# A four-stage transformer block on one core: each engine's steps in another order, and the mask product of the scores as a step of its own

## The edit

Only orders and waits change; every instruction computes what it did. The mask product of the scores, one matmul into `mix_p`, is split from `scores` and stands further ahead, with a wait for `hm0` of the group before. In the loop, TensorE does both gate products before the first up product, the scores before the third up product, the transpose of y before the second batch's down product, and the transpose of n4 one step earlier. VectorE does `stats1` ahead of `n2_low`, both masked products early, `ffn_residual` between the second moments, and `wkv_residual` ahead of `shift4`. ScalarE and GpSimd do the high and low parts of the masked products earlier. Groups 0 and 1 and the tail get orders of their own in the same manner (shown for TensorE alone). Waits are added in `transform_down` and, for the groups written out, to the second gate product, and a few waits of one step swap places.

```diff
@@ -49,10 +49,10 @@
     wkv_pool="rstd ev2 den num y rstdn",
     wkv_act="norm0 norm1 e2_0 e2_1 e1_0 e1_1 norm0n norm1n",
     wkv_pe="nT yT",
-    ffn_pe="nT gate0 up0 gate1 up1 gate2 gate3 up2 up3 down",
-    ffn_act="hi tanh0 tanh1 tanh2 tanh3 hhi1 tanh6 tanh7 hhi0 tanh4 tanh5 hhi2 hhi3",
-    ffn_dve="lo z0 h0 z1 h1 z2 z3 h2 h3 x2",
-    ffn_pool="hlo1 hlo0 hlo2 hlo3",
+    ffn_pe="nT gate0 gate1 up0 up1 gate2 gate3 up2 up3 down",
+    ffn_act="hi tanh0 tanh1 tanh2 tanh3 hhi0 hhi1 tanh6 tanh7 tanh4 tanh5 hhi2 hhi3",
+    ffn_dve="lo z0 z1 h0 h1 z2 h2 z3 h3 x2",
+    ffn_pool="hlo0 hlo1 hlo2 hlo3",
     att_pe="nT scores pT pv",
     att_act="norm0 norm1 nT exp0 exp1 pT norm0n norm1n",
     att_dve="stats0 stats1 aggr0 aggr1 var shift rmax rsum coef x3_0 x3_1 stats0n stats1n "
@@ -60,7 +60,7 @@
     att_pool="rstd rstdn",
     moe_pe="nT logits h0 ohT h1 mask0 mask1",
     moe_act="hi exp hc0 ohT hc1 mhi0 mhi1",
-    moe_dve="lo lmax diff ranked rtop onehot rsum rinv coef hm1 hm0",
+    moe_dve="lo lmax diff ranked rtop onehot rsum rinv coef hm0 hm1",
     moe_pool="mlo0 mlo1",
     out_pe="y",
     out_dve="x4_0 x4_1",
...
@@ -395,8 +404,8 @@
             def wkv_quotient(g):
-                pool.wait_ge(S["wkv_dve"], after("wkv_dve", "rden1", g))
                 pool.wait_ge(S["wkv_pool"], after("wkv_pool", "num", g))
+                pool.wait_ge(S["wkv_dve"], after_all("wkv_dve", ["rden0", "rden1"], g))
                 nc.gpsimd.tensor_tensor(y_t[:, :], num[:, :], rden[:, :], ALU.mult)\
                     .then_inc(S["wkv_pool"], 1)
...
             with pool.Fori(2, GROUPS - 1) as i:
                 root1(i + 1)
+                mask_low(i - 2, 0)
                 root3(i - 1)
                 wkv_weighted(i + 1)
                 wkv_denominator(i + 1)
-                mask_low(i - 2, 0)
+                mask_low(i - 2, 1)
+                hidden_low(i, 0)
                 hidden_low(i, 1)
-                hidden_low(i, 0)
                 wkv_numerator(i + 1)
                 hidden_low(i, 2)
                 hidden_low(i, 3)
                 wkv_quotient(i + 1)
                 root4(i - 1)
-                mask_low(i - 2, 1)
                 root2(i + 1)
             root3(6)
...
@@ -812,22 +821,22 @@
                 n2_high(i)
                 choice_copy(i - 2)
                 ranks_copy(i - 2, 1)
+                mask_high(i - 2, 0)
+                norm1(i + 1)
                 tanh(i, 0)
-                norm1(i + 1)
                 tanh(i, 1)
                 exps2(i + 1)
                 exps1(i + 1)
-                mask_high(i - 2, 0)
                 norm3(i - 1)
+                mask_high(i - 2, 1)
+                hidden_high(i, 0)
                 hidden_high(i, 1)
+                queries(i - 1)
                 tanh(i, 3)
-                queries(i - 1)
-                hidden_high(i, 0)
-                mask_high(i - 2, 1)
                 tanh(i, 2)
                 probabilities(i - 1)
+                hidden_high(i, 2)
                 weights_copy(i - 1)
-                hidden_high(i, 2)
                 hidden_high(i, 3)
                 norm4(i - 1)
                 n4_high(i - 1)
...
@@ -1129,11 +1137,11 @@
             def product_h(g, p):
                 name, done = "ffn_dve", S["ffn_dve"]
+                if p >= 2:
+
+                    dve.wait_ge(S["ffn_pool"], after("ffn_pool", f"hlo{p - 2}", g))
+                dve.wait_ge(S["ffn_pe"], after("ffn_pe", f"up{p}", g))
                 dve.wait_ge(done, after(name, f"z{p}", g))
-                dve.wait_ge(S["ffn_pe"], after("ffn_pe", f"up{p}", g))
-                if p >= 2:
-
-                    dve.wait_ge(S["ffn_pool"], after("ffn_pool", f"hlo{p - 2}", g))
                 nc.vector.scalar_tensor_tensor(h_f[:, p % 2, :], z_g[:, p % 2, :], H_SCALE,
                                                up_p[p % 2][:, :], ALU.mult, ALU.mult).then_inc(done, 1)
...
             with dve.Fori(2, GROUPS - 1) as i:
+                stats1(i + 1)
                 n2_low(i)
-                stats1(i + 1)
                 aggr1(i + 1)
                 var1(i + 1)
+                masked(i - 2, 0)
+                shift1(i + 1)
+                masked(i - 2, 1)
                 stats3(i - 1)
-                shift1(i + 1)
                 aggr3(i - 1)
                 var3(i - 1)
-                masked(i - 2, 1)
                 product_z(i, 0)
                 shift3(i - 1)
+                product_z(i, 1)
                 product_h(i, 0)
-                masked(i - 2, 0)
-                product_z(i, 1)
+                wkv_scan_b(i + 1)
                 product_h(i, 1)
-                wkv_scan_b(i + 1)
                 wkv_values(i + 1)
                 wkv_scan_a(i + 1)
                 wkv_inverse(i + 1, 0)
                 largest_score(i - 1)
                 product_z(i, 2)
+                product_h(i, 2)
+                weights_inverse(i - 1)
                 product_z(i, 3)
-                weights_inverse(i - 1)
-                product_h(i, 2)
+                weights_factor(i - 1)
                 product_h(i, 3)
-                weights_factor(i - 1)
                 wkv_inverse(i + 1, 1)
                 attention_residual(i - 1)
                 stats4(i - 1)
                 aggr4(i - 1)
                 var4(i - 1)
+                wkv_residual(i + 1)
                 shift4(i - 1)
-                wkv_residual(i + 1)
                 stats2(i + 1)
                 aggr2(i + 1)
+                ffn_residual(i)
                 var2(i + 1)
                 n4_low(i - 1)
                 shift2(i + 1)
                 combine(i - 2)
                 largest_logit(i - 1)
                 pick(i - 1)
-                ffn_residual(i)
                 choice_factor(i - 1)
             n2_low(7)
+            masked(5, 0)
             stats3(6)
             aggr3(6)
+            product_z(7, 0)
+            masked(5, 1)
             var3(6)
-            masked(5, 0)
+            product_h(7, 0)
             shift3(6)
-            product_z(7, 0)
-            product_h(7, 0)
-            masked(5, 1)
             product_z(7, 1)
             product_h(7, 1)
             product_z(7, 2)
             product_h(7, 2)
             largest_score(6)
+            weights_inverse(6)
             product_z(7, 3)
+            weights_factor(6)
             product_h(7, 3)
-            weights_inverse(6)
-            weights_factor(6)
             attention_residual(6)
             stats4(6)
             aggr4(6)
...
@@ -1503,6 +1511,8 @@
             def transform_down(j):
                 pe.wait_ge(bfly_done, 4)
+                if j < 3:
+                    pe.wait_ge(prep_lo, 6 + j)
                 if j == 3:
                     pe.wait_ge(down_lo, 2)
                 m = 2 * j % (MI // 2)
@@ -1542,8 +1552,6 @@
                 o.then_inc(S["ffn_pe"], 1)
             def gate(g, p):
-                if p == 0:
-                    pe.wait_ge(S["ffn_dve"], after("ffn_dve", "lo", g))
                 if p < 2:
                     if isinstance(g, int) and g == 1:
                         if p == 0:
@@ -1551,6 +1559,8 @@
                     elif not isinstance(g, int) or g >= 2:
                         pe.wait_ge(S["moe_act"], after("moe_act", f"hc{p}", g - 2))
+                if p == 0 or isinstance(g, int) and p < 2:
+                    pe.wait_ge(S["ffn_dve"], after("ffn_dve", "lo", g))
                 inner_product(0, g, p)
             def up(g, p):
@@ -1614,15 +1624,19 @@
                     pe.wait_ge(S["moe_dve"], after("moe_dve", "hm1", g - 1))
                 to_channels(tp_b, n3).then_inc(S["att_pe"], 1)
-            def scores(g):
+            def score_masks(g):
                 if isinstance(g, int) and g == 0:
                     pe.wait_ge(small_ready, 3)
-                if isinstance(g, int) and g == GROUPS - 1:
+                elif isinstance(g, int) and g == GROUPS - 1:
                     pe.wait_ge(S["moe_dve"], after("moe_dve", "diff", g - 1))
-                pe.wait_ge(S["att_act"], after("att_act", "nT", g))
+                else:
+                    pe.wait_ge(S["moe_dve"], after("moe_dve", "hm0", g - 1))
                 nc.tensor.matmul(mix_p[:, 0:TW], ones_b[:, :], mask_b[:, bass.ds(g * TW, TW)],
                                  start=True, stop=False)
+
+            def scores(g):
+                pe.wait_ge(S["att_act"], after("att_act", "nT", g))
                 for b in range(GB):
                     for k in range(KH):
                         o = nc.tensor.matmul(mix_p[:, b * T:(b + 1) * T], n3T[:, k, b * T:(b + 1) * T],
...
             transform_down(0)
+            transform_down(1)
+            transform_down(2)
+            up(0, 3)
+            transform_down(3)
             up(0, 2)
-            gate(0, 3)
-            transform_down(1)
-            up(0, 3)
-            transform_down(2)
             y_transposed(1)
-            transform_down(3)
```

(239 more changed lines are left out.)

11 lines of the change are left out of this document (4 added, 7 removed), and 28 rows, old and new, of the table GROUP_STEPS.

## The program it belongs to

```python
x = x + tanh(g_xattn[0]) * wkv(time_decay, time_first, layernorm(x), ctx)   # recurrence over T
x = x + tanh(g_ffn[0])   * ffn(layernorm(x))        # Hadamard, gate/up to 1024, silu, Hadamard, down to 256
x = x + tanh(g_xattn[1]) * attend(layernorm(x), ctx, mask)                  # masked softmax(q ctx^T) ctx
x = x + tanh(g_ffn[1])   * experts(layernorm(x))    # argmax over 8 experts, rank-64 A and B
# x: 16 batches x 128 tokens x 256 channels, float32
```

## Baseline

| engine | busy, us | share of the span |
|---|---|---|
| TensorE matmul (PE) | 244.7 | 88% |
| VectorE (DVE) | 215.2 | 77% |
| ScalarE (ACT) | 157.9 | 57% |
| GpSimd (POOL) | 143.6 | 52% |

### Its profile

The page is one execution under the profiler, slowest core; times in us unless marked ns, Lnnn a source line. Parts: engine busy times, 40 slices in busy tenths (PEclk is TensorE's granted clock), DMA queues, the critical chain, the costliest instruction groups (busy, mean ns, idle before and its releaser), DMA issues.

```text
span 278.6 us, 6135 instructions
## 1 busy us (share of the span) xinstructions
PE 244.7 (88%) x2022; PEld 198.8 (71%) x2022; DVE 215.2 (77%) x543; ACT 157.9 (57%) x347; POOL 143.6 (52%) x141
## 2 busy tenths in 40 slices
PE   0599999777978999899999999999999989998663
PEld 0244765666757988798879887988798879887442
DVE  2787989657987997799878988898889886456541
ACT  2765586359444881578257825782578257526350
POOL 5369994653844396138713871387138714430402
PEclk9999999999997999999999999999999999999999
DMA  6999200000000000100000000000100010001000
GB/s 189 407 438 420 111 1 0 2 0 0 4 0 1 2 0 2 40 0 0 0 38 0 0 0 38 0 0 0 38 0 0 0 38 2 0 2 38 2 38 38
DMA packets 3345, 13.14 MB, mean 47 GB/s; under 512 B 634, under 2 KB 1018, under 8 KB 2563
## 3 DMA queue, kind: packets, MB, share of 16 engines
q1 hardware_dynamic: 3330, 12.96, 11.9%
HBM read 10.87 MB, written 2.10 MB: 47 GB/s over the span
## 4 chain that ended last, share of the span: by engine, by line
PE 36%; DVE 19%; POOL 16%; issue 12%; ACT 10%; DMA 3%; SPq 1%; DVEq 1%; POOLq 1%; ACTq 0%
PE gate_p L1448 15%; PE up_p L1448 8%; POOL h_h L455 5%; DVE rden L998 3%; DMA raw_gate<-w_gate_t 3%; ACT n L556 3%; PE down_p L1580 3%; POOL rstd L353 3%; POOL y_t L400 2%; DVE shift L912 2%; POOL num L393 2%; PE tp_b L1442 2%; PE gate_p L1498 2%; DVE st L883 2%; PE tp_a L1442 2%
## 5 line engine op out<-in xcount | busy, mean ns | idle before, releaser
L556 ACT ACTIVATE n<-x_all,shift,rstd 128x256 f32 (+1 forms) x64 | 35.0, 599 | 53.9 <-DVE shift L912 39.4
L353 POOL TENSOR_TENSOR rstd<-var,neg_half 128x2 f32<-128x2 f32 x32 | 22.4, 702 | 64.3 <-DVE var L900 59.7
L1448 PE MATMUL gate_p<-n2h,gate_h 128*128 128x256 f16 x384 | 46.2, 273 | 3.7 <-DVE n2h L1143 3.7
L1580 PE MATMUL down_p<-down_h,h_h 128*128 128x256 f16 x384 | 47.3, 273 | 1.9 <-DVE down_h L1097 1.6
L1448 PE MATMUL up_p<-n2h,up_h 128*128 128x256 f16 x384 | 47.0, 273 | 0.0
L1448 PEld LDWEIGHTS gate_p<-n2h,gate_h 128*128 128x128 f16 x384 | 37.1, 98 | 9.5 <-ACT raw_gate L682 3.0
L455 POOL TENSOR_TENSOR h_h<-h_f,h_h 128x512 f16<-128x512 f32 x32 | 36.6, 1159 | 11.6 <-ACT h_h L693 11.6
L1580 PEld LDWEIGHTS down_p<-down_h,h_h 128*128 128x128 f16 x384 | 37.2, 98 | 7.4 <-DVE down_h L1097 1.9
L1448 PEld LDWEIGHTS up_p<-n2h,up_h 128*128 128x128 f16 x384 | 37.5, 98 | 5.3 <-DVE up_h L1033 0.7
L706 ACT ACTIVATE tanh_g<-gate_p,small 128x256 f32<-128x256 f32 x64 | 26.9, 474 | 15.2 <-PE gate_p L1448 14.7
L883 DVE BATCH_NORM_STATS2 st<-x_all 128x6 f32 (+1 forms) x64 | 24.0, 417 | 6.7 <-DMA x_all<-x_tok 4.2
(11 more groups left out here) (204 smaller groups left out, 415.8 us busy)
## 6 DMA issues: line engine op xcount, KB each, us to landing
c_all<-ctx_tok SPq DMA_DIRECT2D x1, 2048.0 KB, 22.8
out_tok<-x_all SPq DMA_DIRECT2D x8, 256.0 KB, 2.0
x_all<-x_tok SPq DMA_DIRECT2D x1, 1792.0 KB, 15.7
v_all<-ctx_chan SPq DMA_DIRECT2D x1, 1792.0 KB, 19.4
raw_gate<-w_gate_t SPq DMA_DIRECT2D x1, 1024.0 KB, 7.8
raw_up<-w_up_t SPq DMA_DIRECT2D x1, 1024.0 KB, 9.8
raw_down<-w_down_t SPq DMA_DIRECT2D x1, 1024.0 KB, 11.9
a_w<-a_t SPq DMA_DIRECT2D x1, 512.0 KB
```

What stands on the lines that cost most here:

```text
L353: nc.gpsimd.tensor_tensor(dst, src, exponent, ALU.pow).then_inc(done, 1)
L556: nc.scalar.activation(dst[:, b, :], xg(g, b), ACT.Identity, bias=shift[k][:, b:b + 1], scale=rstd[k][:, b:b + 1])\
L1448: o = nc.tensor.matmul(dst, lhs(a), rhs(b), start=first and n == 0, stop=last and n == 2)
L1580: o = nc.tensor.matmul(down_p[:, b * D:(b + 1) * D], h_h[a][:, m, b * T:(b + 1) * T], down_h[w][:, m, :], start=a == w == m == 0, stop=(a, ...
```

## Measured

The edit saved 5.4% of the run time.

The median fell from 281.0 us (four runs, 279.05 to 283.07) to 265.48 us (four runs, 265.24 to 267.89): a ratio of 0.9462, 95% interval 0.9415 to 0.9509. The forecast was 275 us, with a range of 270 to 280.5 us: the direction was right, the size too small by more than half. The profiled execution took 265.69 us, its span is 263.9 us.

What follows compares the result with a forecast made beforehand. The prediction took TensorE to bound the loop (busy 19.39 of 20 us) and summed 281.4 - 4.0 (loop) - 2.0 (first groups) - 0.5 (tail) = 274.9 us. It predicted 275 us, range 270 to 280.5 us.

Steps and rivals of the forecast that it cites:

- 0.5 from the tail: Tail, where TensorE is idle for 10 us: a chain through four engines in which new orders shift little, 0.5 us.
- the term of the first groups: Groups ahead of the loop: of 6.2 us of TensorE stalls, moved n3 and n4 transposes cover 1.2 + 1.5; counted 2.0 us.
- The loop's term: Five loop turns: TensorE stalls hold at most 5.6 us, the new order removes three quarters of them, 4.0 us.
- three arguments: Loop: feed-forward residual leaves n2's low part, norm4 gets products as cover, readout stands one down product later; together 4.0 us.
- The way in which the forecast saw the change making the kernel slower: Loop: early masked products delay n1 and n3 transposes, TensorE stalls 1.4 us a turn; 286 us, chance 0.08 (over 2% slower).

## Afterwards

### Why the prediction was wrong

The forecast was 275 us: 4.0 us from the loop, 2.0 from the first groups, 0.5 from the tail. Measured: 281.0 to 265.48 us; by the two profiles 5.7, 7.5 and 1.5 us.

**The main cause** is that TensorE no longer waits for results that stood behind other work in another engine's queue. About half of the gain lies ahead of the loop, and most of that in group 1, which fell from 30.8 to 25.4 us. There the deciding order is GpSimd's: two 0.7 us inverse roots, which the layernorms of groups 2 and 0 need, now go ahead of the 2.1 us low part of the expert weights A, and three one-time setups (2.8 us) went into earlier places. With these put back in the kernel after (with a norm on ScalarE and the mask product of group 0's scores, which must follow them) it took 270.45 us, 5.0 us more, and group 1 took 30.4 us. The clock does not explain this: in runs with a mean granted clock of 1.000 the two kernels took 269.91 and 270.04 us against 265.24 to 265.69 us.

The same reordering of GpSimd in the kernel before left the time at 281.1 us. Group 1 came down to 27.5 us there, but the setups, now further ahead, held up the denominator of the recurrence and VectorE with it, and group 1 began 1.4 us later. In the kernel before they had stood in a gap, with GpSimd idle for 3.17 us behind them; what kept the roots back was the low part of A. To move that part alone was not tried, so how the 5.0 us divide between it and the setups is not shown.

**The step that failed is the term of the first groups.** It summed TensorE's waits there to 6.2 us (leaving out one of 1.4 us at a gate product), credited those whose transpose moves in TensorE's own order (1.2 us at the n4 transpose, 1.5 us at the logits behind it), and cut that to 2.0 us because "Part will return as VectorE waits". These two gave only 1.0 us: 1.1 and 0.6 us of them remain. The waits of 1.6 us each at the n1 transpose and for the low part of the down weights went wholly, and they had got next to no credit. The last releaser of the n1 transpose was ScalarE's norm; the trail was not followed on, from the norm to VectorE's shift, to GpSimd's root, to the low part of A ahead of the root. New first groups alone, with the old loop and tail, took 273.79 us beside 280.07: 6.3 us where 2.0 had been forecast.

**The clock was left out.** In the profiled execution of before, two waits of TensorE of 1.16 and 1.50 us at the close of group 1, with 0.66 us of transposes between them, were followed by 12 products at half clock. By stretches (TensorE, weight loads, VectorE, ScalarE, GpSimd busy; then the granted clock):

```profile
82.20:84.36 2.16, 0.66 (x5) 0.45 (x5) 1.91 (x7) 0.60 (x1) 0.67 (x1) 0.92 0.00 0
84.36:85.50 1.14, 1.14 (x17) 0.89 (x18) 0.80 (x5) 0.70 (x2) 1.14 (x2) 0.50 0.00 0
85.50:86.50 1.00, 1.00 (x6) 0.74 (x5) 1.00 (x1) 0.59 (x2) 0.99 (x1) 0.50 0.00 0
```

0.50 is 1.2 GHz. The 12 products took 2.58 us on the chain, against 1.33 us after, where the clock stayed at 1.00: 1.25 us in this stretch that no wait shows. In the kernel before with GpSimd's reordering alone the same two waits were not followed by a fall; the products behind them ran at 1.00:

```profile
83.67 0.44 PE L1448 MATMUL mix_p<-wg_h,n4h 128*128 128x8 f16 x12 [1.50 <-DVE n4h L1143]
83.97 1.47 PE L1448 MATMUL gate_p<-n4h,a_h 128*128 128x256 f16 x12
```

So these waits do not settle by themselves whether it falls. The Trainium skill, "TensorE: Matmul & The Clock Gate", section "What's actually happening", says that the throttled clock is the default and activity releases it; the rows agree as far as they show the fall behind idle time. With GpSimd's order put back in the kernel after it fell elsewhere, behind waits of 1.9 and 2.5 us: mean clock 0.60 from 62.78 to 67.00 us, and 24 up products took 4.45 instead of 2.78 us. The clock is the smaller part of the miss: in runs at 1.000 the kernel before took 279.06 to 279.29 us and the kernel after 265.24 to 265.69 us, still over 13 us apart.

**The loop's term was right in kind and too small.** It counted 4.0 of the 5.6 us for which TensorE stalls in five turns. With the new loop alone five turns took 134.0 instead of 139.6 us, as much less as all those stalls, though one of 0.3 us a turn is left; the remainder came out of time booked as busy (four turns: 107.21 of 111.72 us before, 105.95 of 107.16 us after). Of its three arguments one is not borne out: the feed-forward residual did leave its place ahead of VectorE's low part of n2, but that part still starts 2.1 us after its transpose (2.0 before), since another step (stats1) took the place, and the gate product that needs it still starts 2.86 us after the transpose. The other two are that the n4 transpose gets products as cover and that the readout stands later; in the trace both waits are gone (1.4 and 0.8 us in four turns before). No run tried either move alone. As sets the orders need each other: with TensorE's old order in the new loop the kernel took 277.42 us, with the other three engines' old orders 292.56 us, 12 and 27 us above the kernel after.

**What the loop's term did not see** is a small instruction that grew. In the loop before, VectorE's shift4 (the offset of the norm ahead of the experts, two numbers per partition) took 1.1 us in each turn; GpSimd's low part of the masked product began just ahead of it and the two ended together:

```profile
192.05 0.70 POOL L353 TENSOR_TENSOR rstd<-var,neg_half 128x2 f32<-128x2 f32 x1 [0.35 <-DVE var L900]
192.73 1.16 POOL L468 TENSOR_TENSOR hm_h<-raw_gate,hm_h 128x512 f16<-128x512 f32 x1
192.79 1.11 DVE L912 SCALAR_TENSOR_TENSOR shift<-mv,rstd 128x2 f32<-128x2 f32 x1 [0.82 <-POOL rstd L353]
195.17 0.66 PE L1442 MATMUL tp_b<-ident,n 128*128 128x128 f32 x4 [0.36 <-ACT n L556]
```

After, the low part stands further ahead and the shift takes 0.16 us:

```profile
180.89 0.70 POOL L362 TENSOR_TENSOR rstd<-var,neg_half 128x2 f32<-128x2 f32 x1 [0.92 <-DVE var L909]
181.63 0.16 DVE L921 SCALAR_TENSOR_TENSOR shift<-mv,rstd 128x2 f32<-128x2 f32 x1
183.15 0.60 PE L1450 MATMUL tp_b<-ident,n 128*128 128x128 f32 x4
```

With only TensorE's new order in the loop it took 1.11 us again. That 1 us stood on the way to norm4 and was itself no wait in any list; the wait of TensorE behind it, 0.36 us, was among the stalls that the forecast counted. What it cost a turn is not shown: no run moved this step alone.

**The way in which the forecast saw the change making the kernel slower** (masked products ahead of the attention's statistics delay the n1 and n3 transposes) did not come about: in four turns after, the transposes show no wait.

**Left open:** the 2.1 us of the first 56 us (the wait of 1.6 us for the low part of the down weights is gone; by the trace VectorE starts its last piece at 49.05 instead of 51.52 us), the tail's 1.5 us, and the swapped waits inside steps had no run of their own. New first groups alone gained 6.3 us and the new loop alone 4.3; with the tail's 1.5 us this is short of the whole, and the rest is not divided up.

### What to carry to other kernels

- Follow a wait of the bounding engine back through the queues until you reach an instruction that was ready and stood behind others; there the order is to be changed. Here a 0.7 us root stood behind 2.1 us of other work, on an engine busy half of the time.
- Orders of engines that run in lockstep are one object: judge a new set as a whole. Half of it, on either side, was slower than the old set (277.42 and 292.56 us, against 273.79 us with the old loop and tail on all four engines).
- One-time work needs a gap of its own. Three setups that stood in a gap held up nothing; moved ahead of a denominator they held up VectorE by 1.7 us.

### What the runs showed of the hardware that was not expected

A VectorE instruction on two numbers per partition took 1.11 us instead of 0.15 us when GpSimd had started an elementwise pass of 1.16 us 0.06 us earlier, and it ended with that pass. The Trainium skill, "SBUF — State Buffer", section "Summary: rules for kernel authors", says that a VectorE instruction with two SBUF inputs and a GpSimd one that reads SBUF block each other, and that the second to issue waits until the first is done; the rows agree (192.79 + 1.11 = 193.90 us, against 192.73 + 1.16 = 193.89 us).

The clock also spreads the runs. The kernel before took 279.06 to 279.29 us in the runs with a mean granted clock of 1.000, and 281.51 to 281.69 us in those with 0.988; after ran at 1.000 in three of four runs (265.24 to 265.69 us).
